# Stores of relative-position logits issued by GpSimd instead of SyncE in the first stage of an 8-core attention and spectral-mixing kernel

## The chip, the cores and the metric

The kernel runs on all 8 cores of one Trainium2 chip. Each core works by itself on its share of one image. The metric is the device time in microseconds of the slowest core. The engines are TensorE (matmuls, PE in the rows; PEld is its loading of weights), VectorE (DVE), ScalarE (ACT), GpSimd (POOL) and SyncE (SP, which only issues transfers). All of them, and 16 DMA engines per core, run side by side and are tied together by semaphores.

## The reference

Two images of 48x48 tokens with 768 channels. First a group norm, then attention with 12 heads of 64 channels over all 2304 tokens, whose logits get a term for the distance in rows and one for the distance in columns, then a projection and a residual; after that a group norm and a mixing of channels in the Fourier domain.

```python
qkv = (x.reshape(B, S, dim) @ qkv_w + qkv_b).reshape(B, S, 3, nh, hd)
attn = jnp.einsum('bqc,bkc->bqk', q * scale, k)
rel_h = jnp.einsum('bhwc,hkc->bhwk', r_q, Rh)
rel_w = jnp.einsum('bhwc,wkc->bhwk', r_q, Rw)
attn = attn + rel_h[:, :, :, :, None] + rel_w[:, :, :, None, :]
out = jax.nn.softmax(attn) @ v
x = x + (out @ proj_w + proj_b)
x = x + spectral_mix(group_norm(x))   # rfft2, two block products with gelu, irfft2
```

## The kernel before

The program has three blocks, `prepare`, `attend` and `mix`. The change lies in `prepare`, which lasts from the start to about 570 us. It normalises x, computes q and k for six pairs of heads (a pair fills 128 partitions), the row logits and column logits of every q, and v, and writes all of it to scratch tensors in HBM, from which `attend` reads.

Products run in the order of `PRODUCTS`: first q and k of pair 0 side by side, then q of pairs 1 to 5, then k of pairs 1 to 5, each in five chunks of 480 or 384 tokens. For each product ScalarE adds the bias (`bias`), VectorE splits the result in a rounded and a remaining part (`split_qk`), and SyncE stores both (`store_qk`, 480 KB for a chunk of q). The weights of the tile after the next are loaded behind the first chunk of a tile (`load_w`, 384 KB in pieces of 512 bytes).

Between the matmuls of the products TensorE computes the relative logits of the pair before (`relate`), 12 groups per head pair: groups 0 to 5 are row logits, 6 to 11 column logits, each for 8 of the 48 rows or columns and for the two heads s = 0, 1. `rel_groups` says which groups go into which product (2, 2, 3, 2 and 3). ScalarE rounds a group (`round_rel`, L637), VectorE subtracts (`split_rel`, L736), and TensorE may overwrite a bank of PSUM only three groups later, when VectorE is done with it.

Row logits of a group go to one of three SBUF buffers (`h_hl`, tile `row_split`, `NHB` = 3), and each head's part is stored by itself: 144 KB, 48 partitions with two pieces of 1536 bytes. ScalarE waits, before it rounds row group m, for the store of group m - 3 to land (`h_stored`). Column logits of a whole pair gather in one buffer (`w_hl`, tile `column_split`) and are stored after group 11, two stores of 864 KB, 48 partitions with two pieces of 9216 bytes each. ScalarE waits for them before the first column group of the next pair (`w_stored`).

SyncE does its issues in one fixed order: ahead of `store_qk(n)` come the stores of the groups that were worked in during product n (`store_rel`), and each waits for its data. `load_wv`, the load of the first half of the value weights, reuses the memory of these buffers: SyncE waits there until all logits are stored. GpSimd issues only the load of the tables `rev` in this block.

Of the kernel before, what the change touches and what calls it, by code (L numbers as in the profile page):

```python
# [7 lines left out]
F32 = mybir.dt.float32  # L8
# [13 lines left out]
BATCHES, H, W, C = 2, 48, 48, 768  # L22
# [4 lines left out]
HEADS, D = 12, 64  # L27
PAIRS = HEADS // 2
# [156 lines left out]
RQ = 8  # L185
RG = H // RQ
RGROUPS = 2 * RG
FIRST_SLOT = 3
NHL, NXN, NHB, NGB = 3, 3, 3, 3
# [7 lines left out]
PRODUCTS = [(i, c) for c in range(QC) for i in range(2)] + [(i, c) for i in range(2, len(TILES)) for c in range(QC)]  # L197
# [3 lines left out]
def rel_groups(i, c):  # L201

    if not 2 <= i < 2 + PAIRS:
        return []
    return [(i - 2, g) for g in range(c * RGROUPS // QC, (c + 1) * RGROUPS // QC)]
# [18 lines left out]
def prepare(nc, x_d, qkv_w, qk_bias, qkv_b, ident_d, ind_d, indT_d, rev_d, hot_max_d,  # L224
            qHL, kHL, vD, relH, relW, maxD):

    with ExitStack() as ctx:
# [5 lines left out]
        def sem(name):  # L233
            return ctx.enter_context(nc.semaphore("prepare_" + name))
# [32 lines left out]
        with ExitStack() as early:  # L267
# [3 lines left out]
            w_hl = sb("column_split", [P, 2, S], F32R)  # L271
            h_hl = sb("row_split", [P, NHB, 2, RQ * W], F32R)
# [39 lines left out]
        rel_lo = sem("rel_lo")  # L312
        h_stored = [sem(f"row_stored{i}") for i in range(NHB)]
        w_stored = sem("column_stored")
# [30 lines left out]
        def row_groups(o, g):  # L345

            return o * RG + min(g, RG)
# [21 lines left out]
        with nc.Block() as block:  # L369
            @block.sync  # L370
            def _(sp):
# [33 lines left out]
                            sp.dma_start(kHL[o][:, part].rearrange("p (j n) -> p j n", j=KG)[:, :, r0 * KW:(r0 + ROWS[c]) * KW],  # L405
                                         src[:, part].rearrange("p (j n) -> p j n", j=KG)).then_inc(hl_stored[n % NHL], 16)

                def store_rel(o, g):
                    if g < RG:
                        sp.wait_ge(rel_lo, 2 * (o * RGROUPS + g + 1))  # L410
                        b = row_groups(o, g) % NHB
                        for s in range(2):
                            sp.dma_start(relH[o, s].rearrange("a r q -> r a q")[:, :, g * RQ * W:(g + 1) * RQ * W],
                                         h_hl.bitcast(F32)[s * D:s * D + H, b]).then_inc(h_stored[b], 16)
                    if g == RGROUPS - 1:
                        sp.wait_ge(rel_lo, 2 * (o + 1) * RGROUPS)
                        for s in range(2):
                            sp.dma_start(relW[o, s].rearrange("a r q -> r a q"), w_hl.bitcast(F32)[s * D:s * D + W]
                                         ).then_inc(w_stored, 16)

                for i in range(4):
                    load_w(i)
                for n, (i, c) in enumerate(PRODUCTS):
                    for o, g in rel_groups(*PRODUCTS[n - 1]) if n else []:
                        store_rel(o, g)
                    store_qk(n)
                    if c == 0 and 2 <= i < len(TILES) - 2:
                        load_w(i + 2)
                    if c == 0 and 2 + PAIRS <= i < 2 + PAIRS + VHALVES:
                        load_wv(i - 2 - PAIRS)  # L430
                    if c == 0 and i == 2 + PAIRS + VHALVES:

                        sp.wait_ge(wv_split, VHALVES)
                        sp.dma_start(wvraw[D:P].rearrange("p t n -> p (t n)"), hot_max_d).then_inc(hot_loaded, 16)
                        sp.dma_start(vb[:], qkv_b[2 * C:3 * C].rearrange("(a c) -> a c", a=1).broadcast_to([P, C])
                                     ).then_inc(hot_loaded, 16)
# [28 lines left out]
            @block.gpsimd  # L465
            def _(pool):
                for s in range(2):

                    pool.dma_start(rev[s * D:(s + 1) * D], rev_d).then_inc(rev_loaded, 16)

            @block.tensor
            def _(pe):
# [1563 lines left out]
```

## Time and profile before

| | |
|---|---|
| median of 3 runs | 1994.42 us (1990.72 to 1998.71) |
| the profiled execution | 2000.74 us |
| its span on the slowest core, core 1 | 1999.0 us |
| spans of the eight cores | 1968.4 to 1999.0 us |
| granted TensorE clock, core 1 | 0.968 of full speed |
| DMA, mean over the span | 121 GB/s |

The profile is of core 1, and times in it are from the start of its span. A wait of an engine is put down to what came last. A transfer's issue is not busy time; "us to landing" counts from the start of the issue to the last of its semaphore's updates. A transfer's issue lasts longer than usual where the engine has to wait to hand it over. Queue q1 is SyncE's, q10 ScalarE's, q0 GpSimd's, and all share the 16 DMA engines.

### The profile page before, as it was taken

To read this page: it belongs to the slowest core of one execution; us is meant where nothing else is said; L and a number is where in the kernel's file an instruction comes from. 1 tells how busy PE (TensorE), PEld (TensorE's weight loads), DVE (VectorE), ACT (ScalarE), POOL (GpSimd) and SP (SyncE) were. 2 spreads that over 40 slices of the span, in tenths; PEclk is the share of its full clock that TensorE was granted. 3 is DMA by queue.
4 is the path that set the end of the run, shared out by engine and by line. 5 is a ranking of instruction groups with operands and counts; after the bars stand their busy time and mean duration, and the time that the engine had idled before them with its cause. 6 is when DMAs were issued, how large, how long until landed. Compare 5 with 4: busy or idle time off the path is not lost. (4 is left out here: it accounts for less than half of the span.)

```text
span 1999.0 us, 29415 instructions; the slowest of 8 cores (1968.4 to 1999.0 us)
## 1 busy us (share of the span) xinstructions
PE 1838.3 (92%) x10734; PEld 1267.0 (63%) x10734; DVE 1480.3 (74%) x1789; ACT 770.1 (39%) x1471; POOL 228.7 (11%) x383
## 2 busy tenths in 40 slices
PE   2999999989947999999999999999999999999977
PEld 1877777889934556565655655555655565566657
DVE  5756564558835889899988998798989987666624
ACT  1544443100003434444444444444444444555431
POOL 0000000000001121212121211112111111111100
PEclk9998999999977999999999999999999999999988
DMA  5355465754367573635354534444453436332123
GB/s 181 117 151 165 136 157 151 217 136 104 86 120 154 130 146 86 158 97 132 97 131 112 133 95 109 124 113 114 103 149 90 110 90 160 102 105 61 36 58 110
DMA packets 191431, 241.03 MB, mean 121 GB/s; under 512 B 28435, under 2 KB 179575, under 8 KB 189063
## 3 DMA queue, kind: packets, MB, share of 16 engines
q1 hardware_dynamic: 161304, 197.33, 39.1%
q0 software_dynamic: 15104, 34.47, 6.9%
q10 hardware_dynamic: 14880, 7.35, 1.4%
q8 instruction: 87, 1.43, 0.3%
q14 instruction: 56, 0.46, 0.1%
HBM read 170.77 MB, written 68.27 MB: 120 GB/s over the span
## 5 line engine op out<-in xcount | busy, mean ns | idle before, releaser
L1420 ACT ACTIVATE attend_prob<-attend_s 128x480 f32<-128x480 f32 (+1 forms) x1080 | 540.2, 553 | 683.0 <-PE attend_s L1336 681.8
L1455 DVE TENSOR_REDUCE attend_part_max<-attend_guest 128x1 f32<-128x768 f32 x540 | 507.9, 951 | 126.3 <-PE attend_guest L1232 124.9
L1487 DVE TENSOR_TENSOR attend_prob_sum<-attend_prob_sum,attend_prob 128x960 f32<-128x960 f32 (+1 forms) x480 | 538.2, 1121 | 29.7 <-ACT attend_prob L1420 25.2
L1308 PE MATMUL attend_sum<-attend_prob,attend_v 128*64 128x480 f32 (+1 forms) x2160 | 482.9, 569 | 0.0
L1335 PE MATMUL attend_s<-attend_q_block,attend_k_block 128*128 128x480 f32 (+1 forms) x1080 | 417.6, 387 | 70.1 <-DMA attend_v<-v_scratch 38.0
L1336 PE MATMUL attend_s<-attend_q_block,attend_k_block 113*128 113x480 f32 (+1 forms) x1080 | 406.5, 376 | 0.0
L1232 PEld LDWEIGHTS attend_guest<-attend_ka,attend_qa 128*128 128x128 f32 x1080 | 183.6, 190 | 184.0 <-issue 108.5
L1232 PE MATMUL attend_guest<-attend_ka,attend_qa 128*128 128x384 f32 x1080 | 299.7, 365 | 0.1
L1335 PEld LDWEIGHTS attend_s<-attend_q_block,attend_k_block 128*128 128x128 f32 x1080 | 205.9, 191 | 138.1 <-issue 73.0
L1308 PEld LDWEIGHTS attend_sum<-attend_prob,attend_v 128*64 128x64 f32 x2160 | 134.3, 137 | 219.8 <-issue 135.4
L1336 PEld LDWEIGHTS attend_s<-attend_q_block,attend_k_block 113*128 113x128 f32 x1080 | 206.8, 191 | 13.7
L527 PE MATMUL prepare_product<-prepare_xn_hi,prepare_w_split 128*128 128x480 f32 (+1 forms) x720 | 183.0, 399 | 5.2 <-DVE prepare_xn_hi L706 2.8
L527 PEld LDWEIGHTS prepare_product<-prepare_xn_hi,prepare_w_split 128*128 128x128 f32 x720 | 139.0, 200 | 29.4 <-DVE prepare_xn_hi L706 3.6
L774 DVE TENSOR_REDUCE prepare_part_max<-prepare_guest 128x1 f32<-128x768 f32 x108 | 102.6, 958 | 26.6 <-PE prepare_guest L546 23.0
L510 PE MATMUL prepare_guest<-prepare_q_row,prepare_rel_tables 64*48 64x48 f32 x2304 | 88.2, 233 | 19.7 <-DVE prepare_row_split L736 18.1
L510 PEld LDWEIGHTS prepare_guest<-prepare_q_row,prepare_rel_tables 64*48 64x48 f32 x2304 | 76.6, 129 | 43.6 <-DVE prepare_row_split L736 22.5
L576 PE MATMUL prepare_product<-prepare_wv_split,prepare_xn_hi 128*128 128x384 f32 x432 | 95.5, 341 | 0.8 <-ACT prepare_k_row L623 0.8
L527 PE MATMUL prepare_product<-prepare_xn_lo,prepare_w_split 128*128 128x480 f32 (+1 forms) x360 | 92.8, 389 | 0.0
L736 DVE TENSOR_TENSOR prepare_column_split<-prepare_guest,prepare_column_split 48x384 fp32r<-48x384 f32 x72 | 60.2, 836 | 33.5 <-ACT prepare_column_split L637 32.2
L736 DVE TENSOR_TENSOR prepare_row_split<-prepare_guest,prepare_row_split 48x384 fp32r<-48x384 f32 x72 | 40.0, 555 | 59.8 <-ACT prepare_row_split L637 58.0
L576 PEld LDWEIGHTS prepare_product<-prepare_wv_split,prepare_xn_hi 128*128 128x128 f32 x432 | 77.9, 191 | 1.1 <-issue 1.1
L637 ACT ACTIVATE prepare_column_split<-prepare_guest 48x384 fp32r<-48x384 f32 x72 | 59.9, 832 | 40.5 <-PE prepare_guest L510 39.5
(149 smaller groups left out, 1277.7 us busy)
## 6 DMA issues: line engine op xcount, KB each, us to landing
attend_q_block<-row_logits_scratch SPq DMA_DIRECT2D x720, 30.0 KB
attend_k_block<-k_split_scratch SPq DMA_DIRECT2D x108, 192.0 KB, 3.8
attend_q_block<-q_split_scratch SPq DMA_DIRECT2D x48, 360.0 KB
q_split_scratch<-prepare_qk_split SPq DMA_DIRECT2D x24, 480.0 KB, 3.7
k_split_scratch<-prepare_qk_split SPq DMA_DIRECT2D x48, 240.0 KB, 3.3
attend_q_block<-q_split_scratch SPq DMA_DIRECT2D x48, 240.0 KB
row_logits_scratch<-prepare_row_split SPq DMA_DIRECT2D x72, 144.0 KB, 3.1
column_logits_scratch<-prepare_column_split SPq DMA_DIRECT2D x12, 864.0 KB, 9.8
```

The costliest lines, as they stand in the source:

```text
L510: mm = nc.tensor.matmul(rel_bank(n, s)[:, u * W:(u + 1) * W], rev[head, axis, H - 1 - r:2 * H - 1 - r], q[:, r] if axis == 0 else q[:, :, ...
L527: mm = nc.tensor.matmul(psP[n % 2][:, 0:QN[c]], whl[:, i % 2, wp, ct], natural(xp[:, ct])[:, Q0[c] // W:Q0[c] // W + ROWS[c]], start=k == ...
L576: mm = nc.tensor.matmul(psP[m % 2][:, 0:VN], xp[:, ct, t * P:(t + 1) * P], wv[:, vh, wp, ct], start=k == 0, stop=k == 3 * CT - 1)
L736: nc.vector.tensor_tensor(rel_split(o, g, s, 1), rel_logits(o, g, s), rel_split(o, g, s, 0).bitcast(F32), ALU.subtract).then_inc(rel_lo, 1)
L774: nc.vector.tensor_reduce(part_max[:, s, t, j:j + 1], bank[:, :, 0:HN], mybir.AxisListType.XY, ALU.max).then_inc(guest_read, 1)
L1232: mm = nc.tensor.matmul(psG[g][:, i, 0:HN], qa[s][:, t * P:(t + 1) * P], ka[n % 2][:, s, j * GK + i * HN:j * GK + (i + 1) * HN], start=Tru ...
L1308: mm = nc.tensor.matmul(psO[s * D:(s + 1) * D, 0:QN[c]], v[:, key_tile(t), s * D:(s + 1) * D], prob[:, (n * SLOTS + m) % NPB, s, 0:QN[c]], ...
L1335: nc.tensor.matmul(out, k0[:, s, keys], q0[:, s, cols], start=True, stop=False)
L1336: nc.tensor.matmul(out, k1[:, s, keys], q1[:, s, j, cols], start=False, stop=True).then_inc(scores, 1)
L1420: nc.scalar.activation(prob[:, (n * SLOTS + m) % NPB, s, 0:QN[c]], psS[(2 * m + s) % NSB][:, 0:QN[c]], ACT.Exp).then_inc(exped, 1)
L1455: nc.vector.tensor_reduce(part_max[:, half, t, j:j + 1], psG[g][:, :, 0:HN], mybir.AxisListType.XY, ALU.max).then_inc(guest_read, 1)
L1487: nc.vector.tensor_tensor(sums, sums, prob[:, buf, :, 0:QN[c]], ALU.add).then_inc(added, 1)
```

## The change

`store_rel` and its calls move from SyncE's program to GpSimd's, each store with the same wait, the same data and the same semaphore. SyncE keeps the stores of q and k and all loads. GpSimd issues the logit stores of all pairs in the order of the groups.

```diff
--- before.py
+++ after.py
@@ -405,24 +405,9 @@
                             sp.dma_start(kHL[o][:, part].rearrange("p (j n) -> p j n", j=KG)[:, :, r0 * KW:(r0 + ROWS[c]) * KW],
                                          src[:, part].rearrange("p (j n) -> p j n", j=KG)).then_inc(hl_stored[n % NHL], 16)
 
-                def store_rel(o, g):
-                    if g < RG:
-                        sp.wait_ge(rel_lo, 2 * (o * RGROUPS + g + 1))
-                        b = row_groups(o, g) % NHB
-                        for s in range(2):
-                            sp.dma_start(relH[o, s].rearrange("a r q -> r a q")[:, :, g * RQ * W:(g + 1) * RQ * W],
-                                         h_hl.bitcast(F32)[s * D:s * D + H, b]).then_inc(h_stored[b], 16)
-                    if g == RGROUPS - 1:
-                        sp.wait_ge(rel_lo, 2 * (o + 1) * RGROUPS)
-                        for s in range(2):
-                            sp.dma_start(relW[o, s].rearrange("a r q -> r a q"), w_hl.bitcast(F32)[s * D:s * D + W]
-                                         ).then_inc(w_stored, 16)
-
                 for i in range(4):
                     load_w(i)
                 for n, (i, c) in enumerate(PRODUCTS):
-                    for o, g in rel_groups(*PRODUCTS[n - 1]) if n else []:
-                        store_rel(o, g)
                     store_qk(n)
                     if c == 0 and 2 <= i < len(TILES) - 2:
                         load_w(i + 2)
@@ -467,6 +452,23 @@
                 for s in range(2):
 
                     pool.dma_start(rev[s * D:(s + 1) * D], rev_d).then_inc(rev_loaded, 16)
+
+                def store_rel(o, g):
+                    if g < RG:
+                        pool.wait_ge(rel_lo, 2 * (o * RGROUPS + g + 1))
+                        b = row_groups(o, g) % NHB
+                        for s in range(2):
+                            pool.dma_start(relH[o, s].rearrange("a r q -> r a q")[:, :, g * RQ * W:(g + 1) * RQ * W],
+                                         h_hl.bitcast(F32)[s * D:s * D + H, b]).then_inc(h_stored[b], 16)
+                    if g == RGROUPS - 1:
+                        pool.wait_ge(rel_lo, 2 * (o + 1) * RGROUPS)
+                        for s in range(2):
+                            pool.dma_start(relW[o, s].rearrange("a r q -> r a q"), w_hl.bitcast(F32)[s * D:s * D + W]
+                                         ).then_inc(w_stored, 16)
+
+                for o in range(PAIRS):
+                    for g in range(RGROUPS):
+                        store_rel(o, g)
 
             @block.tensor
             def _(pe):
```

SyncE around the last product of a head pair and the first of the next; the piece repeats for each pair. q_split_scratch, row_logits_scratch and column_logits_scratch are the HBM tensors that `store_qk` and `store_rel` write, prepare_w_raw is the buffer of `load_w`. Lines with - are of before, with + of after.

```order
 L400 DMA q_split_scratch<-prepare_qk_split 256x1x384
-L418 DMA column_logits_scratch<-prepare_column_split 48x2x2304 x2
 L400 DMA q_split_scratch<-prepare_qk_split 256x1x480
 L381 DMA prepare_w_raw<-in_qkv_w 128x6x128
-L413 DMA row_logits_scratch<-prepare_row_split 48x2x384 x4
-L400 DMA q_split_scratch<-prepare_qk_split 256x1x480
-L413 DMA row_logits_scratch<-prepare_row_split 48x2x384 x4
-L400 DMA q_split_scratch<-prepare_qk_split 256x1x480
-L413 DMA row_logits_scratch<-prepare_row_split 48x2x384 x4
-L400 DMA q_split_scratch<-prepare_qk_split 256x1x480
+L400 DMA q_split_scratch<-prepare_qk_split 256x1x480 x3
 L400 DMA q_split_scratch<-prepare_qk_split 256x1x384
```

The stores at L413 and L418 are gone, and the stores of q follow one another, each waiting for VectorE's split alone; the load of weights comes behind the same store of q as before.

GpSimd in `prepare`, before: the load of the tables, then the end of the block and the start of `attend`.

```order
L465 UNCONDITIONAL_BRANCH
L469 DMA prepare_rel_tables<-in_rev 64x190 x2
L369 UNCONDITIONAL_BRANCH
L1099 UNCONDITIONAL_BRANCH
L1101 MEMSET attend_ones 128x64
```

GpSimd in `prepare`, after; the last two rows come six times in all, once for each head pair.

```order
L450 UNCONDITIONAL_BRANCH
L454 DMA prepare_rel_tables<-in_rev 64x190 x2
L461 DMA row_logits_scratch<-prepare_row_split 48x2x384 x12
L466 DMA column_logits_scratch<-prepare_column_split 48x2x2304 x2
L461 DMA row_logits_scratch<-prepare_row_split 48x2x384 x12
```

The twelve row stores of the next pair stand behind the two column stores on GpSimd, as they did on SyncE, but without the stores of q and the load of weights between them. The order of instructions on TensorE, VectorE and ScalarE is the same in both kernels.

## Rows read from the trace of the kernel before

**Rows 1.** The page's part 1: busy us, share of the span, instructions

```profile
PE 1838.3 (92%) x10734; PEld 1267.0 (63%) x10734; DVE 1480.3 (74%) x1789; ACT 770.1 (39%) x1471; POOL 228.7 (11%) x383
```

**Rows 2.** Busy us by stretch, counts in brackets; then TensorE clock, DMA share, GB/s

```profile
95.14:130.25 35.11, 35.11 (x475) 28.49 (x476) 22.60 (x36) 19.05 (x29) 0.00 (x0) 1.00 0.42 131
130.25:170.84 40.59, 36.40 (x475) 29.56 (x476) 23.27 (x37) 18.91 (x30) 0.00 (x0) 0.96 0.58 156
...
150.00:153.00 3.00, 3.00 (x26) 2.56 (x23) 2.84 (x6) 2.76 (x5) 0.00 (x0) 0.51 0.86 272
```

**Rows 3.** Waits, 40 to 360 us: engine, line, releaser, us, times, longest

```profile
DVE prepare_row_split L736 <- ACT prepare_row_split L637: 58.0, 15, 10.1
ACT prepare_row_split L637 <- DMA row_logits_scratch<-prepare_row_split: 51.4, 7, 10.3
...
PE prepare_guest L510 <- DVE prepare_row_split L736: 18.1, 5, 4.2
```

**Rows 4.** Timeline at a boundary, ScalarE and TensorE: start, us, what, idle before

```profile
147.57 0.99 ACT L637 ACTIVATE prepare_row_split<-prepare_guest 48x384 fp32r<-48x384 f32 x2 [10.26 <-DMA row_logits_scratch<-prepare_row_split]
...
149.28 1.52 PE L510 MATMUL prepare_guest<-prepare_q_row,prepare_rel_tables 64*48 64x48 f32 x32 [4.19 <-DVE prepare_row_split L736]
```

**Rows 5.** Timeline of VectorE, 129 to 133 us

```profile
129.46 0.41 DVE L724 TENSOR_SCALAR prepare_qk_split<-prepare_q_row 128x480 fp32r<-128x480 f32 x1
...
130.48 0.56 DVE L663 CAST prepare_w_split<-prepare_w_raw 128x768 fp32r<-128x768 f32 x1
...
132.06 1.14 DVE L736 TENSOR_TENSOR prepare_row_split<-prepare_guest,prepare_row_split 48x384 fp32r<-48x384 f32 x2
```

**Rows 6.** Timeline of SyncE's issues, 129 to 145 us

```profile
129.46 0.78 SPq L418 DMA_DIRECT2D column_logits_scratch<-prepare_column_split  x2
130.59 2.89 SPq L400 DMA_DIRECT2D q_split_scratch<-prepare_qk_split  x1
133.52 2.89 SPq L381 DMA_DIRECT2D prepare_w_raw<-in_qkv_w  x1
136.46 7.84 SPq L413 DMA_DIRECT2D row_logits_scratch<-prepare_row_split  x4
```

**Rows 7.** Issues at 129.46, 129.81, 130.59, 133.52 us: KB, us to landing

```profile
column_logits_scratch<-prepare_column_split SPq DMA_DIRECT2D x1, 864.0 KB, 6.8
...
column_logits_scratch<-prepare_column_split SPq DMA_DIRECT2D x1, 864.0 KB, 13.5
...
q_split_scratch<-prepare_qk_split SPq DMA_DIRECT2D x1, 480.0 KB, 14.4
...
prepare_w_raw<-in_qkv_w SPq DMA_DIRECT2D x1, 384.0 KB, 13.2
```

**Rows 8.** SyncE's queue, 131:135 and 143:147 us: packets, MB, share of 16 engines

```profile
q1 hardware_dynamic: 93, 0.81, 96.6%
...
q1 hardware_dynamic: 933, 1.08, 85.9%
```

**Rows 9.** A GpSimd issue (busy, mean ns), and DMA issues by kind

```profile
L1144 POOL DMA_DIRECT2D attention_scratch<-attend_o x25 | 15.0, 599 | 7.4 <-POOL attend_o L1141 7.4
...
row_logits_scratch<-prepare_row_split SPq DMA_DIRECT2D x72, 144.0 KB, 3.1
...
v_scratch<-prepare_v_out ACTq DMA_DIRECT2D x36, 192.0 KB, 2.1
...
sum_scratch<-attend_inverse POOLq DMA_DIRECT2D x40, 1.9 KB, 2.6
```

**Rows 10.** SyncE's queue (q1) and ScalarE's (q10), 422 to 426 us

```profile
q1 hardware_dynamic: 201, 0.89, 93.4%
q10 hardware_dynamic: 198, 0.10, 14.5%
```

**Rows 11.** Timelines of SyncE, VectorE and TensorE at the last pair's end

```profile
346.70 0.37 SPq L393 DMA_DIRECT2D prepare_wv_raw<-in_qkv_w  x1
...
355.19 1.36 DVE L741 CAST prepare_wv_split<-prepare_wv_raw 128x2304 fp32r<-128x2304 f32 x1 [5.62 <-DMA prepare_wv_raw<-in_qkv_w]
...
361.00 2.22 PE L527 MATMUL prepare_product<-prepare_xn_hi,prepare_w_split 128*128 128x480 f32 x6 [2.32 <-ACT prepare_k_row L623]
```

## The prediction

> **What bounds the kernel now.** The page comes first. TensorE is busy 92% of the span [rows 1], so what moves the end is time in which it idles or is granted the lower clock. The change touches the first stage only, so the second view is that stage, cut at the same point of each head pair, the first row split of ScalarE. The first pair takes 35.1 us with TensorE at work all the time. The second takes 40.6 us with 36.4 us of it busy, although both hold 475 matmuls [rows 2]. Something costs 5.5 us from the second pair on. The third view, the waits of the stage, names it: ScalarE waits 51.4 us, seven times, for a store of row logits to land. VectorE waits for ScalarE, and TensorE waits 18.1 us in five pieces for VectorE [rows 3]: six head pairs have five boundaries, and each has this wait. So 10 us of waiting at ScalarE are only about 4 us on TensorE.
>
> The fourth view is one boundary in order of time. ScalarE's row split of group 3 starts at 147.57 us, 10.26 us late, and TensorE goes on at 149.28 after 4.19 us of idleness [rows 4]. In 150 to 153 us it is granted 0.51 of full speed, the lower level of 1.2 GHz, where the first pair had 1.00 throughout [rows 2]. 4.19 us of idle time and about 1.3 us of lower clock make the 5.5. A landing 4.19 us earlier, at 143.4, would cost TensorE nothing; each microsecond between 143.4 and 147.6 costs it one.
>
> Why is that store late? VectorE had split the first group of the new pair by 132.06 + 1.14 = 133.2 us [rows 5]. SyncE issues in one order: the two column stores at 129.46, a q store at 130.59, the load of weights at 133.52, and only at 136.46 the row stores, four of which take it 7.84 us to issue [rows 6]. The q store and the load also took 2.89 us each to issue: the queue was full. The column stores landed 6.8 and 13.5 us after their issue, at 136.3 and 143.3, the q store at 145.0 and the weights at 146.7 [rows 7]. The landing at 147.5 is thus 4.2 us behind the column stores, and in these 4.2 us the rest of q, the weights and the first rows went through. The column stores are the slow part: in 131 to 135 us 93 packets took 96.6% of 16 engines, 0.81 MB, so 0.70 us for a packet of 9216 bytes (88 of them; five are tiny). In 143 to 147 us 933 packets took 85.9%, 59 ns each, 20 GB/s per engine instead of 13 [rows 8].
>
> **The change, part by part.** *Removed from SyncE:* 84 issues, 72 of rows and 12 of columns, and the waits before them. SyncE waits on TensorE's path for nothing here; its own time is no term. What counts is what no longer stands in one queue.
>
> *Added to GpSimd:* the same 84, in the order of the groups. GpSimd has nothing else in this stage. A store of 128x480 costs it 599 ns to issue, and its smallest transfers land after 2.6 us in the median, where ScalarE's 192 KB land after 2.1 [rows 9]; by these a GpSimd transfer starts 0.5 to 1 us later than one of SyncE. I take **+0.7 us**. Two stores per group are 1.2 us of issue, against a group every 2.9 us (12 in the first pair's 35.1), so the engine keeps up. The same 0.7 us inside a pair is free: a row store lands 3.1 us after its issue at the median [rows 9], and its buffer, one of three, is wanted again three groups, some 8.8 us later. That cover is missing only behind the column stores.
>
> *Moved:* at the boundary GpSimd's queue holds columns, rows, rows; SyncE's holds q (480 KB), weights (384 KB) and, since nothing blocks it, the next q (480 KB) at about 136 instead of 144.3 us (136.46 + 7.84). The bytes are the same, the order is not: the first rows need no longer wait for q and weights, but share the 16 engines with them while they and the columns go out. How two queues share is to be seen in the value stage, where stores of 512 bytes from ScalarE go beside SyncE's loads of 3072 and 9216 bytes: in 422 to 426 us 198 packets of the one and 201 of the other [rows 10]. That is turn about, packet for packet. A column store of 864 KB is 96 packets, 6 per engine if they are spread evenly; two are 12, and the first group of rows (2 x 144 KB, 1536 bytes a packet) is 12 more. Turn about lets 24 of SyncE's packets pass, at 59 ns 1.4 us. Not all of it delays the columns: their packets go at 13 GB/s per engine where others reach 20, so something other than the engine holds them (only 48 partitions are read), and that is relieved while an engine does something else. I take half, **+0.7 us** (bounds 0 and 1.4). The first rows themselves are 0.295 MB at 20 GB/s on 16 engines, **0.9 us**, and I give the last packets **0.3 us** to land.
>
> Sum: 143.3 + 0.7 + 0.7 + 0.9 + 0.3 = 145.9, against 147.5. So 1.6 us at each of five boundaries, **8 us**. It stays short of the 4.19 us that would end the stall, so the lower clock stays too, and I take nothing for it. Bounds per boundary: all foreign packets free and a start 0.5 us late give 145.0, 2.5 us and with part of the clock 3.5; everything of SyncE first gives a loss, below.
>
> The counts of 201 and 198 do not tell single turns from equal long ones. If an engine took a dozen packets or more of a queue in one turn, q and weights, 864 KB or 0.885 MB, would nearly all pass before the first rows: at 20 GB/s on 16 engines that is 2.8 us in place of my 0.7, and the sum 143.3 + 0.7 + 2.8 + 0.9 + 0.3 = 148.0, half a microsecond later than now. This has a place among the rivals. The Trainium skill (DMA: Bandwidth & Descriptors, Queues, rings and completion order) speaks for that case: it says that a DMA engine drains a whole packet, typically 9 to 17 descriptors, from one ring before it goes to the next.
>
> *GpSimd's own cost beside VectorE:* when the column stores are issued, VectorE runs a scaling of 0.41 us and a cast of 0.56 us [rows 5]. If these held up GpSimd's queue, it would be by at most 1.0 us per boundary, 5 us in all. I take nothing beyond the 0.7 above, since its rows come from stages in which VectorE is busy too (74% of the span [rows 1]). The Trainium skill (SBUF — State Buffer, SBUF: two separate sides) warns of just this: a GpSimd transfer's descriptors cannot be written while VectorE copies in its two-port mode; no row here shows it.
>
> *The last pair.* SyncE issues the load of the value weights at 346.70, when all logits are stored, and VectorE awaits its landing 5.62 us and TensorE behind it 2.32 us [rows 11]. After the change the columns land 0.7 to 1.4 us later, and the load is issued that much later; but part of the key stores and weights ahead of it will have gone out beside the columns. I take 0, with -2 and +1.5 as bounds.
>
> The profiled execution took 2000.74 us at a span of 1999.0 us; 2000.74 - 8 = 1992.7. The median of the runs shown is 6.3 us lower, so **1986 us**. A measurement of this kernel can tell about 0.5%, 10 us, from nothing.
>
> **The rivals.**
> *The stall goes away (chance 0.25).* If columns and rows get through the separate queue well before 143.4 + 1 us, the 5.5 us of each boundary go nearly whole: up to 27 us, 1967. For it: four issues took 7.84 us, so SyncE was blocked while some of the 16 engines may have had nothing to do, and 131 to 135 us carried only 0.81 MB against 1.08 in 143 to 147. A second queue fills such holes. Against it: the second column store alone lands at 143.3, and it is in the new queue too.
> *Nothing to be seen (0.14).* With the long turns above the rows land 0.5 us later at five boundaries, and GpSimd's later start shifts the value weights by 1: 1994.4 + 2.5 + 1 = 1998. For it: the two counts are as equal with long turns. Against it: the column packets go in few turns then too, and are done the sooner.
> *Slower (0.13).* SyncE's queue wins: all of q, weights and the next q, 1344 KB (1.38 MB), go before the first rows. At 1.08 MB in 55 engine-us that is 4.4 us per engine, so 143.3 + 0.7 + 4.4 + 0.9 + 0.3 = 149.6, 2.1 us later than now at five boundaries, 10.5, and 1.5 for the value weights: 2006. It decides from the point where the rows land 2 us after 147.5. The counts of 201 and 198 [rows 10] speak against so one-sided a share.
>
> **How the numbers follow.** The forecast (a smaller stall, 3 to 13 us gained) has 0.48; about a third of it lies over 10 us. Faster by over 0.5%: 0.25 + 0.15 = 0.40. Within: the rest of the forecast, and the case of nothing, 0.33 + 0.14 = 0.47. Slower: 0.13. The likeliest case alone would be 1981 to 1992. The range reaches to the stall ended at 1967 and to 2001, most of the way to the slower case; what lies outside is about a tenth on either side.
>
> **What would show it.** In the trace after: ScalarE's wait for row stores about 43 us instead of 51.4 and TensorE's behind VectorE about 10 instead of 18.1; the second pair in 39 us instead of 40.6; GpSimd's issues near 0.6 us; column stores landing at 13 to 15 us; SyncE's issue of a q store at the boundary well under the 2.89 us of before. A ScalarE wait that is gone means the first rival, one grown past 12 us at each boundary the last. Wrong altogether would be a wait inside a pair for a row store, or key stores that VectorE waits for.

## The result and the profile after

The changed kernel is slower: 2003.95 us in the median (2000.6 to 2008.41, 13 runs) beside 1995.2 of the kernel before on the same chips, a ratio of 1.0035 with a 95% interval of 1.0021 to 1.0048, so 7 us (0.0035 of 1995). 1986 us was forecast, in a range up to 2001. In this and the later comparisons the ratio stands for the verdict: some executions of every kernel here are disturbed by a lower clock on one die; the ratios leave these out, a bare median does not.

The profiled execution is the one of 2008.41 us, span 2006.6 us on core 4. The page's engines and queues come first.

```profile
PE 1838.1 (92%) x10734; PEld 1268.0 (63%) x10734; DVE 1481.9 (74%) x1789; ACT 770.5 (38%) x1471; POOL 278.5 (14%) x467
DMA packets 186823, 241.03 MB, mean 120 GB/s; under 512 B 28435, under 2 KB 172663, under 8 KB 184455
...
q1 hardware_dynamic: 151896, 176.09, 35.6%
q0 software_dynamic: 19904, 55.71, 12.0%
```

TensorE and VectorE have the same work as before [rows 1]; GpSimd's 50 us more are the 84 issues. The bytes are the same 241.03 MB. The stage, cut at the same points as [rows 2], and the clock behind the stall:

```profile
96.64:131.75 35.11, 35.11 (x475) 28.48 (x476) 22.81 (x36) 19.08 (x30) 7.30 (x13) 1.00 0.42 131
131.75:175.16 43.41, 36.95 (x475) 30.06 (x476) 23.36 (x37) 19.09 (x29) 8.26 (x15) 0.92 0.57 146
154.00:157.00 3.00, 3.00 (x22) 2.56 (x19) 2.84 (x6) 2.79 (x6) 1.73 (x4) 0.50 0.84 229
```

The first pair takes 35.11 us as before, to the hundredth. The second takes 43.4 where 40.6 were. The waits, to be read beside [rows 3]:

```profile
DVE prepare_row_split L738 <- ACT prepare_row_split L639: 70.6, 15, 14.5
ACT prepare_row_split L639 <- DMA row_logits_scratch<-prepare_row_split: 64.1, 7, 14.7
...
PE prepare_guest L512 <- DVE prepare_row_split L738: 31.2, 5, 8.6
```

The same three waits at the same five places, each longer: 64.1 us at ScalarE instead of 51.4, 31.2 at TensorE instead of 18.1 (24.7 to 33.0 over the eight cores, where before had 17.9 to 19.8). The boundary in order of time answers to [rows 4] and [rows 6]. GpSimd's timeline in 128 to 160 us (start, us, what, idle before):

```profile
131.21 1.42 POOL L466 DMA_DIRECT2D column_logits_scratch<-prepare_column_split  x2 [17.69 <-DVE prepare_column_split L738]
134.98 2.42 POOL L461 DMA_DIRECT2D row_logits_scratch<-prepare_row_split  x4 [2.35 <-DVE prepare_row_split L738]
```

SyncE's:

```profile
132.08 0.51 SPq L400 DMA_DIRECT2D q_split_scratch<-prepare_qk_split  x1
132.64 3.60 SPq L381 DMA_DIRECT2D prepare_w_raw<-in_qkv_w  x1
137.46 22.50 SPq L400 DMA_DIRECT2D q_split_scratch<-prepare_qk_split  x3
```

ScalarE's:

```profile
151.34 0.99 ACT L639 ACTIVATE prepare_row_split<-prepare_guest 48x384 fp32r<-48x384 f32 x2 [12.54 <-DMA row_logits_scratch<-prepare_row_split]
```

And TensorE's:

```profile
153.05 1.56 PE L512 MATMUL prepare_guest<-prepare_q_row,prepare_rel_tables 64*48 64x48 f32 x32 [6.46 <-DVE prepare_row_split L738]
```

GpSimd issues the columns 0.3 us after VectorE has split the last group (at 130.92), where SyncE did it at once; with the rows it comes 0.3 us after their split, at 134.98, where SyncE came to them 3.3 us after it. The rows are handed over 3 us sooner, and yet the end is worse: ScalarE's next row split starts 13.5 us after the start of the last one, where it was 11.3. The transfers' landings say why (issues at 131.21, 131.77, 132.08, 132.64 and 135.55 us, the last being the second row store of the first group):

```profile
column_logits_scratch<-prepare_column_split POOLq DMA_DIRECT2D x1, 864.0 KB, 7.6
...
column_logits_scratch<-prepare_column_split POOLq DMA_DIRECT2D x1, 864.0 KB, 17.8
q_split_scratch<-prepare_qk_split SPq DMA_DIRECT2D x1, 480.0 KB, 20.7
...
prepare_w_raw<-in_qkv_w SPq DMA_DIRECT2D x1, 384.0 KB, 22.2
row_logits_scratch<-prepare_row_split POOLq DMA_DIRECT2D x1, 144.0 KB, 15.7
```

The first column store lands in 7.6 us (6.8 before [rows 7]), the second in 17.8 instead of 13.5. The q store beside it needs 20.7 instead of 14.4 and the weights 22.2 instead of 13.2: nobody's traffic got through sooner. The rows landed right behind the columns, 15.7 us after their issue.

In the median of the eight cores, a pair's last column split falls further behind that of before by 2.3, 2.2, 2.6, 2.1 and 0.6 us at the five boundaries. At the fifth, where stores of k and not of q go beside the columns, the rows land 18.0 us after the column issue instead of 17.5; at the first four they land 1.7 to 3.0 us later than before. The last column split comes 9.6 us later, the end of the span 8.8.

### The profile page after: what moved, and what is told of

Same layout as the page of the kernel before. It is cut to its first block and busy times, and to the rows that moved or that the text cites. A ratio compares the mean times of both kernels' runs of the same rounds, so it can differ in the third digit from the quotient of the medians.

```text
span 2006.6 us, 29415 instructions; the slowest of 8 cores (1986.2 to 2006.6 us)
## 1 busy us (share of the span) xinstructions
PE 1838.1 (92%) x10734; PEld 1268.0 (63%) x10734; DVE 1481.9 (74%) x1789; ACT 770.5 (38%) x1471; POOL 278.5 (14%) x467
## 2 busy tenths in 40 slices
DMA packets 186823, 241.03 MB, mean 120 GB/s; under 512 B 28435, under 2 KB 172663, under 8 KB 184455
## 5 line engine op out<-in xcount | busy, mean ns | idle before, releaser
L1338 PEld LDWEIGHTS attend_s<-attend_q_block,attend_k_block 113*128 113x128 f32 x1080 | 206.9, 192 | 13.6
L512 PE MATMUL prepare_guest<-prepare_q_row,prepare_rel_tables 64*48 64x48 f32 x2304 | 88.4, 233 | 32.5 <-DVE prepare_row_split L738 31.2
```

The source lines that it names most:

```text
L512: mm = nc.tensor.matmul(rel_bank(n, s)[:, u * W:(u + 1) * W], rev[head, axis, H - 1 - r:2 * H - 1 - r], q[:, r] if axis == 0 else q[:, :, ...
L1338: nc.tensor.matmul(out, k1[:, s, keys], q1[:, s, j, cols], start=False, stop=True).then_inc(scores, 1)
```

## The experiments

Two theories stood at the start. A: the transfers that SyncE now issues beside the column stores stretch them. B: GpSimd's queue carries column stores more slowly by itself. A third, D, came with the runs: it takes both the rows and SyncE's stores, each let in beside or behind the columns, to stretch them. A1, A2 and A3 in some of the expectations are forms of A. Twelve kernels were run. All change `prepare` alone. Times are ratios to the kernel before, run beside each on the same chip. "Column" is the landing of the second column store after its issue, "rows" that of the first group's second store after the same moment, both in us and as the median over the eight cores and the five boundaries of the profiled execution; the rows shown are of its slowest core. In half_columns both count from the issue of the second head's first half, which comes 1.4 us after the first column issue; in the changed kernel the second column store comes 0.6 us after it.

| kernel | behind the columns in their queue | beside them, in another queue | column | rows | ratio (95%) |
|---|---|---|---|---|---|
| before | q, weights, rows | nothing | 13.4 | 17.4 | 1 |
| changed | rows | q, weights, next q | 17.1 | 18.9 | 1.0035 (1.0021 to 1.0048) |
| hold | rows | nothing | 13.2 | 14.1 | 0.9901 (0.986 to 0.9943) |
| rows_pool | q, weights, next q | rows | 14.8 | 17.9 | 0.9991 (0.9969 to 1.0013) |
| cols_pool | nothing | q, weights, rows | 13.6 | 17.2 | 1.0036 (1.0011 to 1.0061) |
| swap | rows | q, weights, next q | 16.4 | 20.3 | 1.0093 (1.007 to 1.0115) |
| late_weights | rows | q, next q | 16.2 | 17.5 | 1.0001 (0.9987 to 1.0015) |
| hold_second | rows | q, weights | 16.7 | 18.2 | 1.003 (1.0012 to 1.0047) |
| rows_first | rows, q, weights | nothing | 12.1 | 13.4 | 0.9892 (0.9875 to 0.9908) |
| buffers4 | q, weights, rows | nothing | 13.4 | 17.5 | 0.988 (0.985 to 0.991) |
| hold_rows | nothing | q, weights, next q | 14.4 | 18.5 | 1.0031 (1.0002 to 1.006) |
| rows_first4 | rows, q, weights | nothing | 12.1 | 13.4 | 0.9856 (0.9827 to 0.9885) |
| after4 | rows | q, weights, next q | 17.8 | 19.7 | 0.9942 (0.9915 to 0.997) |
| half_columns | rows | q, weights, next q | 16.0 | 17.2 | 1.0019 (1.0001 to 1.0036) |

**hold.** SyncE waits for the column stores before its first store of a new tile.

```diff
                 for n, (i, c) in enumerate(PRODUCTS):
+                    if c == 0 and 3 <= i <= 2 + PAIRS:
+                        sp.wait_ge(w_stored, (i - 2) * 32)
                     store_qk(n)
```

> The changed kernel, but SyncE holds the first store of q (and the load of weights behind it) at each head-pair boundary until both column stores have landed. Theory A (packets of SyncE's queue, taken turn about, stretch the column stores that the rows stand behind): the second column store lands 13.5 to 14.5 us after its issue again instead of 17 to 18, the rows about 1.5 us after it, ScalarE's wait falls to 9 or 10 us per boundary, and the kernel is 5 to 12 us faster than the one before. Theory B (a software queue moves column stores more slowly by itself): the second column store still takes 17 us, and the time stays at 2000 to 2006.

Measured 0.9901, 20 us. The wait of its slowest core for row stores (total, times, longest):

```profile
ACT prepare_row_split L641 <- DMA row_logits_scratch<-prepare_row_split: 36.1, 6, 7.3
```

Its second column store at the first boundary (KB, us to landing):

```profile
column_logits_scratch<-prepare_column_split POOLq DMA_DIRECT2D x1, 864.0 KB, 13.0
```

On the software queue the column store takes 13.0 us when nothing goes beside it. Theory B falls; what was added at the same time was the traffic beside. The gain is larger than expected. With the rows at 14.1 TensorE is nearly free of the wait, and in the second pair of this core (145.4 to 181.8 us) it is granted 1.00 throughout:

```profile
PE prepare_guest L514 <- DVE prepare_row_split L740: 5.3, 5, 1.3
```

**rows_pool** and **cols_pool.** Only the row stores, or only the column stores, are on GpSimd.

Against the changed kernel, rows_pool gives the columns back to SyncE (what goes from GpSimd's program is left out here and below):

```diff
+                def store_rel(o, g):
+                    if g == RGROUPS - 1:
+                        sp.wait_ge(rel_lo, 2 * (o + 1) * RGROUPS)
+                        for s in range(2):
+                            sp.dma_start(relW[o, s].rearrange("a r q -> r a q"), w_hl.bitcast(F32)[s * D:s * D + W]
+                                         ).then_inc(w_stored, 16)
...
+                    for o, g in rel_groups(*PRODUCTS[n - 1]) if n else []:
+                        store_rel(o, g)
```

cols_pool gives the rows back:

```diff
+                def store_rel(o, g):
+                    if g < RG:
+                        sp.wait_ge(rel_lo, 2 * (o * RGROUPS + g + 1))
+                        b = row_groups(o, g) % NHB
+                        for s in range(2):
+                            sp.dma_start(relH[o, s].rearrange("a r q -> r a q")[:, :, g * RQ * W:(g + 1) * RQ * W],
+                                         h_hl.bitcast(F32)[s * D:s * D + H, b]).then_inc(h_stored[b], 16)
...
+                    for o, g in rel_groups(*PRODUCTS[n - 1]) if n else []:
+                        store_rel(o, g)
```

> Only the 72 row stores go through GpSimd; the column stores stay with q and weights on SyncE. Theory A: the rows no longer stand behind the columns but share with them, so they land some 4 to 6 us after their issue, the wait of ScalarE at the boundary goes, and the kernel is 20 to 28 us faster than before. Theory B (row stores on the software queue are slow): a wait of ScalarE stays or appears inside a pair, gain under 10 us.

> Only the 12 column stores go through GpSimd; rows, q and weights stay on SyncE in the order of before. Theory A: columns are stretched to 17 us or more as in the changed kernel, but the rows stand behind q and weights only and go turn about with the columns: 864 KB plus 288 KB of SyncE beside the columns, so the rows land at about 140 to 146 us in the scale of before, where 147.5 was; 0 to 20 us faster than before. Theory B: columns 17 us, rows not earlier than before, same or slower.

rows_pool gains nothing, 0.9991: theory A's 20 to 28 us do not come. What came is what had been written for theory B, a wait that stays, but the row stores are on the same software queue in hold and land 0.9 us behind the columns there. The rows do not overtake: alone in their queue from 131.95 us on they land 17.9 us after the column issue. ScalarE's wait for them, and then the second column store:

```profile
ACT prepare_row_split L642 <- DMA row_logits_scratch<-prepare_row_split: 54.1, 7, 13.5
```

```profile
column_logits_scratch<-prepare_column_split SPq DMA_DIRECT2D x1, 864.0 KB, 14.9
```

In cols_pool the second column store and the q store beside it:

```profile
column_logits_scratch<-prepare_column_split POOLq DMA_DIRECT2D x1, 864.0 KB, 13.4
q_split_scratch<-prepare_qk_split SPq DMA_DIRECT2D x1, 480.0 KB, 14.3
```

This was the surprise: 864 KB of q and weights go beside the column stores, and the second still lands in 13.4 us, the q store in 14.3. Both theories had put the columns at 17 us here. So foreign packets by themselves do not stretch the columns, as theory A said they do; rows beside them, with q and weights behind, cost 1.4 us (14.8 against 13.4 in rows_pool). The rows land when they did before, and the kernel is not faster. A pair takes as long as before (39.9 us from its first row split to its last column split, in the median, in both), so that the 1.0036 does not come from the boundaries; where it comes from is open.

**swap.** Row and column stores stay on SyncE; q and k stores and the loads of weights go to GpSimd, by moving `load_w`, `load_wv`, `store_qk` and their loop; two lines of it:

```diff
-                        sp.dma_start(qHL[o][:, :, Q0[c]:Q0[c] + QN[c]], src).then_inc(hl_stored[n % NHL], 16)
+                        pool.dma_start(qHL[o][:, :, Q0[c]:Q0[c] + QN[c]], src).then_inc(hl_stored[n % NHL], 16)
```

> The other way about: row and column stores stay on SyncE's hardware queue, q and k stores and the loads of weights go through GpSimd. Theory A (sharing, whichever queue is which): the second column store is stretched to 16 us or more beside q and weights, and the time is 2 to 12 us above the one before. Theory B (the software queue is what is slow): the column stores land in 13.5 us and the first rows 1.5 us after them, 8 to 15 us faster than before unless a late store of q makes VectorE wait.

1.0093, and the column store on the hardware queue is stretched as on the software queue (16.4 in the median, 16.8 here):

```profile
column_logits_scratch<-prepare_column_split SPq DMA_DIRECT2D x1, 864.0 KB, 16.8
```

It does not matter which kind of queue holds which. That columns and rows are in one and q in another is enough. The time is theory A's in sign, but 18.6 us above the kernel before where 2 to 12 were expected; its rows land later than in any other kernel, at 20.3.

**late_weights** and **hold_second.** What of SyncE's stream does it? One loads the weights behind the fourth store of a tile, the other holds only the second q store.

```diff
-                    if c == 0 and 2 <= i < len(TILES) - 2:
+                    if c == 3 and 2 <= i < len(TILES) - 2:
                         load_w(i + 2)
```

```diff
+                    if c == 1 and 3 <= i <= 2 + PAIRS:
+                        sp.wait_ge(w_stored, (i - 2) * 32)
                     store_qk(n)
```

> The changed kernel with the load of the next weights (384 KB in 512-byte pieces) issued behind the fourth store of a tile instead of the first, so that it is not beside the column stores; the two q stores stay. Theory A1 (it is the number of packets, turn about: the weights are 48 of SyncE's 80 per engine): the second column store lands about 14.5 us after its issue instead of 17.3, and the kernel is at least as fast as the one before. Theory A2 (it is the q stores, which read the same partitions as the columns and rows; the load only writes): the column store still takes 16 us or more, time 1998 to 2004.

> The changed kernel, SyncE holding only the second q store of a tile (the one that the change frees 8 us earlier) until the columns have landed; the first q store and the weights go at once. Theory A3 (the freed second q store is what stretches the columns): the second column store lands in 13.5 to 14 us as with only the columns on GpSimd, time 5 to 12 us below the one before. Theories A1 and A2: 16 us or more for the column store, time equal to the one before or above.

Column stores at 16.2 and 16.7 us: without the weights 0.9 us less than in the changed kernel, without the second q 0.4, without any of the three (hold) 3.9. Neither the weights nor the second q store alone is the cause: with either of them gone most of the stretch is left. late_weights has the column landing of theory A2 and the time of A1: it is level with the kernel before, 1.0001, as its rows are too, 17.5 against 17.4. hold_second is as A1 and A2 had it, and A3 falls.

**hold_rows.** GpSimd holds the rows until the columns have landed.

```diff
                 for o in range(PAIRS):
+                    if o:
+                        pool.wait_ge(w_stored, o * 32)
                     for g in range(RGROUPS):
                         store_rel(o, g)
```

> The changed kernel, but GpSimd holds the row stores of a pair until the column stores of the pair before have landed; SyncE's q stores and weights go freely. Theory D (the column packets are slowed only when both the rows behind them and SyncE's stream keep the other engines at work): the second column store lands in 13.5 to 14.5 us instead of 17.1, though SyncE's traffic is all there; the rows then land 3 to 4 us later beside that traffic, so the time is near the one before, 1992 to 2002. Theory A1 (turns of SyncE's packets alone stretch the columns): 16.5 us or more, and with the rows behind it 2008 or more.

All of SyncE's traffic is beside the columns, more than in hold_second, and the second column store takes 13.9 us here, 14.4 in the median:

```profile
column_logits_scratch<-prepare_column_split POOLq DMA_DIRECT2D x1, 864.0 KB, 13.9
q_split_scratch<-prepare_qk_split SPq DMA_DIRECT2D x1, 480.0 KB, 14.4
```

That is theory D. Rows without q: 13.2 (hold). q and weights without the next q: 13.6 (cols_pool, whose rows are issued only 9.0 us after the columns), and with the next q but without rows 14.4. Both, with q in another queue than the columns: 16.0 to 17.8. rows_pool, where q stands behind the columns in their own queue, has 14.8, so it matters too that q can go beside them.

The packet records show the same thing at the pieces themselves. A boundary has 192 column pieces of 9216 bytes, and 30 to 40 of them start 8 us or more after the first column issue. These late ones took 0.95 us each before, on the mean over the eight cores and five boundaries; 0.91 in cols_pool, 0.94 in hold, 0.98 in hold_rows, 1.03 in rows_pool, 1.08 in late_weights, 1.15 in swap, 1.16 in hold_second and 1.24 in the changed kernel, nearly in the order of the column landings. The pieces that start sooner took 0.68 to 0.72 us in all of these kernels.

The rows, started at 142.7, land 18.5 us after the column issue, and 1.0031 is what the changed kernel has. Its time came out at the slow end of what was expected.

**half_columns.** Four column stores of 432 KB in pieces of 4608 bytes instead of two of 864 KB.

```diff
                         for s in range(2):
-                            pool.dma_start(relW[o, s].rearrange("a r q -> r a q"), w_hl.bitcast(F32)[s * D:s * D + W]
-                                         ).then_inc(w_stored, 16)
+                            for half in range(2):
+                                cols = slice(half * S // 2, (half + 1) * S // 2)
+                                pool.dma_start(relW[o, s].rearrange("a r q -> r a q")[:, :, cols],
+                                               w_hl.bitcast(F32)[s * D:s * D + W, :, cols]).then_inc(w_stored, 16)
```

> The changed kernel with each column store cut in two along the tokens (four stores of 432 KB, pieces of 4608 bytes instead of 9216). Theory A1 (SyncE's packets pass one for one, so what matters is how many packets the columns have): 24 turns per engine instead of 12, the last column store lands 18.5 us or more after the issue of the first of the second head's stores, and the time is 5 us or more above the changed kernel. Theory D (the column packets themselves move more slowly while the other engines are kept at work): the same bytes take the same 17 us, and the time stays within 3 us of the changed kernel's.

The last column store of the first boundary, issued 0.55 us after the first of the second head:

```profile
column_logits_scratch<-prepare_column_split POOLq DMA_DIRECT2D x1, 432.0 KB, 16.4
```

Counted from the issue of the very first column store, this landing comes after 18.4 us, as in the changed kernel; in the median after 17.4 against 17.7. (The 16.0 against 17.1 of the table owe most of their difference to the later point that they count from.) If turns taken packet for packet were what stretches the columns, pieces of half the size would let twice as many foreign packets pass and land later. They land at the same time, so such turns are not the limit. The interval of 1.0019 overlaps that of the changed kernel.

**rows_first.** All on SyncE; at a boundary the rows of the first two groups go ahead of q and weights.

```diff
+                    if c == 0 and 3 <= i < 2 + PAIRS:
+                        continue
+                    if c == 1 and 3 <= i < 2 + PAIRS:
+                        store_qk(n - 1)
+                        load_w(i + 2)
                     store_qk(n)
```

> The kernel before, everything on SyncE, but at a head-pair boundary the row stores of the first two groups are issued ahead of the q store and the weights. If what matters is only that nothing but the rows goes behind the columns: columns in 13.4 us, the rows within 1.5 us after them, ScalarE's wait 7 us per boundary, 12 to 22 us faster than before and no slower than holding SyncE beside GpSimd's stores. If a second queue is needed for that gain: under 8 us.

0.9892, 21 us: the order alone brings what hold brought, without a second queue. Columns 12.1, rows 1.3 behind them.

**buffers4.** A fourth buffer for row splits in the kernel before.

```diff
-NHL, NXN, NHB, NGB = 3, 3, 3, 3
+NHL, NXN, NHB, NGB = 3, 3, 4, 3
```

> The kernel before with four row buffers instead of three: group 4 of a pair is the first that waits for a store, not group 3. If the 5.5 us of each boundary are wholly the wait for a buffer: the wait falls by a group's pace, the row store has 2.4 to 3 us more, and the kernel is 12 to 20 us faster. If the pace is set by the transfers (bytes through the queue): under 5 us.

0.988, 24 us, a little over what was expected. The transfers land as before (13.4, 17.5), so one buffer more takes the stall away with the transfers at the same pace.

**rows_first4** and **after4** are the same line in rows_first and in the changed kernel.

> Everything on SyncE, rows of a new pair ahead of q and weights, and four row buffers: both gains in one kernel. If they remove parts of one stall: 24 to 30 us faster than before (1965 to 1971), TensorE's wait for row splits at the boundaries gone. If they overlap wholly: 20 to 23 us, as each by itself.

> The changed kernel with four row buffers. If the change costs only through the later landing of the first row stores (1.5 us per boundary, 2.3 with the clock), then with 5 us more time at each boundary part of it is hidden but not all: 15 to 22 us faster than before, 4 to 10 us slower than the kernel before with four buffers. If it costs in another way too, it is slower than that kernel by more than 10 us.

rows_first4 is the fastest, 0.9856 or 29 us. Its second pair takes 35.11 us, TensorE busy all the time at the full clock, as the first pair of before (columns as in [rows 2]):

```profile
128.36:163.47 35.11, 35.11 (x475) 28.48 (x476) 23.28 (x37) 19.08 (x30) 0.00 (x0) 1.00 0.65 181
```

ScalarE's wait for row stores falls to a quarter of the 51.4 us of before:

```profile
ACT prepare_row_split L642 <- DMA row_logits_scratch<-prepare_row_split: 12.5, 6, 2.6
```

after4 gives 0.9942, 12 us faster than before and 12 slower than buffers4 (0.9942 - 0.988 = 0.006). The expectation was 15 to 22 faster than before and 4 to 10 slower than buffers4, and more than 10 was to mean that the change costs in another way too. With intervals of 0.003 on either ratio the 12 us do not decide that. Its columns are at 17.8 and rows at 19.7, later than in the changed kernel. The fourth buffer pays only part of the change's price.

## Why the prediction was wrong

**What bounded the kernel** was right: the five stalls of 5.5 us are worth 29 us in rows_first4, and four buffers or another order take them away.

The terms of the sum are measured here from one mark that lies before the transfers, ScalarE's first row split of the pair, in the median over the eight cores and five boundaries.

**GpSimd's later start**, 0.7 us, was about right: the first column store lands 6.9 us after the mark instead of 6.1, so 0.8, of which 0.3 is its later issue. GpSimd's issues take 572 and 665 ns, near the 599 taken:

```profile
L461 POOL DMA_DIRECT2D row_logits_scratch<-prepare_row_split x72 | 40.9, 572 | 197.4 <-DVE prepare_row_split L738 196.9
L466 POOL DMA_DIRECT2D column_logits_scratch<-prepare_column_split x12 | 7.9, 665 | 100.9 <-DVE prepare_column_split L738 100.9
```

**The failed step** is the share of the two queues: "I take half, +0.7 us (bounds 0 and 1.4)". The second column store lands 17.1 us after the mark instead of 13.0; less the 0.8 of the start this is 3.3 us, over twice the upper bound. The bound was made from SyncE's packets that pass in turn, 24 of them at 59 ns. hold_rows and cols_pool show that this part is small (0 to 0.6 us by the same count). What was missing is another loss: the column packets themselves become slower when rows and q are both let in, the late ones by a third (0.95 to 1.24 us). SyncE's queue between 137 and 143 us of before (packets, MB, share of 16 engines):

```profile
q1 hardware_dynamic: 741, 0.97, 72.9%
```

The two queues at the same place after, 139 to 147 us:

```profile
q0 software_dynamic: 214, 0.90, 64.2%
q1 hardware_dynamic: 643, 0.66, 30.1%
```

94% of the engines' time is taken (64.2 and 30.1) and 195 GB/s moved (1.56 MB in 8 us), where before 162 GB/s (0.97 MB in 6 us) came out of 73%. More is moved in all, and the stores that end last pay for it. I argued that the columns' resource would be relieved by an engine that does something else, and halved the charge for it. The argument has the wrong sign, as the column pieces took longer and not shorter. The reading that fits is this: the engines that are through with their columns early had less to do before, because SyncE was blocked at 2.89 us an issue; after the change they have both rows and q, and slow down those that still hold columns. That the columns are stretched when both are let in is shown by the runs; who slows whom is not, because the packet records do not name the engine. Nor do they tell how much of the 3.3 us the slower pieces make on the engine that ends last: over all 16 it is 1.0 us (12 pieces, 0.08 us more each), and the rest lies between slower pieces on that engine and foreign packets ahead of them.

**The first rows**, 0.9 + 0.3 us behind the columns, measured 1.8. So the sum was 1.6 us earlier and came out 2.0 later (18.9 us after the mark against 16.9).

**The price of a landing**, 1 us per us, held: with the rows 2.0 us later a pair is 2.0 us longer, 41.8 us from its first row split to its last column split where it was 39.9. The lower clock stayed, as assumed: in 154 to 157 us TensorE is at 0.50, and it had been idle for 6.46 us.

**The last pair** was taken at 0, with -2 and +1.5 as bounds. From its last column split to the value weights it is 0.7 us longer, and 0.7 more to the last key product, inside the bounds.

**Within a pair** no new wait for a row store appeared: one of 0.8 us stands right behind a boundary, as in the kernel before. VectorE does wait for a key store, once, at the last pair's end. It did so before the change too, which the prediction, naming such a wait as a sign of being wrong, had not seen. In the median of the eight cores the wait is 6.5 us before and 7.2 after, where two cores also have a second one of 3.2 us. Core 1 of before:

```profile
DVE prepare_qk_split L724 <- DMA k_split_scratch<-prepare_qk_split: 6.4, 1, 6.4
```

The scaling and the cast of VectorE hurt nothing that can be seen: hold has GpSimd's columns at 13.2 us beside the same instructions. The Trainium skill (SBUF — State Buffer, SBUF: two separate sides) says that GpSimd cannot write a transfer's descriptors while VectorE copies in its two-port mode; if that occurred here, it is within the 0.5 us by which the first column store lands later after its issue (7.4 instead of 6.9 us).

**The rivals.** The slower case had the right sign and the right landing (2.1 us later where 2.0 came), but by luck, for its mechanism did not occur: SyncE's queue did not win, its q landed 20.6 us after the columns' issue instead of 15.3. Long turns had 0.5 us later for the rows, and only the 0.7 of the start for the columns, which came 4.1 later. The Trainium skill (DMA: Bandwidth & Descriptors, Queues, rings and completion order) says that an engine drains a whole packet, typically 9 to 17 descriptors, from one ring before the next. That would have given the right sign here. No run shows such turns, and cols_pool speaks against them: q's 480 KB pass beside the columns, and the columns land 0.2 us later than before after their issue. By an estimate from the packet records, one turn of q is 16 pieces of 0.08 us on each engine, 1.3 us, if the pieces are spread evenly. I gave the slower side 0.13 because I saw only redistribution of the same work, and no way in which the sum of the work could grow.

**Open:** which resource the column packets wait for. They read 48 partitions and write rows of 9216 bytes to HBM, q reads all 128 partitions, the rows read the same 48. In the kernel before, a third of these pieces took 0.3 to 0.4 us, over a quarter 0.6 to 0.8 and a tenth 1.2 to 1.4, which looks like something shared by one, two or four at a time; no run tests it. A kernel with a store of the same shape from other partitions would tell; it was not tried.

## What to carry to other kernels

Before a transfer is moved to a second queue because it stands behind others, ask what the first queue's blocking was good for. Here it kept the DMA engines free for the slowest stores, and the second queue let in 1.4 MB (q, weights and the next q) beside them. Where one transfer is wanted urgently, put it ahead in the same queue, hold back what is not urgent, or give its buffer one more turn: these gave 1.1, 1.0 and 1.2%, the second queue cost 0.35%.

## What the runs showed of the hardware

GpSimd's queue joins pieces: the changed kernel has 186823 packets where the page of before has 191431. The difference, 4608, is that of 72 x 96 = 6912 row pieces of 1536 bytes and a third as many of 4608. The 9216-byte pieces stayed single. SyncE's queue joined none: cols_pool, with the rows on it, has 191431 again.

Two queues side by side moved more (195 GB/s instead of 162 while columns were under way) and still finished everyone later, counted from the issue of the second column store: q at 20.6 us instead of 15.3, weights at 22.2 instead of 16.6, columns at 17.1 instead of 13.4. Another order of the stores in one queue, with only the rows behind the columns (rows_first), brought the columns down to 12.1.

The pieces of one store slow down with the traffic that is let in: the late column pieces, of 9216 bytes each, took 0.87 us in rows_first, 0.95 before and 1.24 in the changed kernel.
